# Slot comparisons in 16-bit numbers, a later table load, one low half on GpSimd and six idle products, in a fused attention and expert kernel

## The chip, the cores and the metric

The kernel runs on one core of one Trainium2 chip. The metric is the device time of one execution in microseconds (us). The engines are TensorE (PE in the profile, PEld for its weight loads), VectorE (DVE), ScalarE (ACT), GpSimd (POOL) and SyncE (SP).

## What is computed

The input is x (4, 512, 256). One post-norm layer follows: causal attention with 16 heads of width 16 and a rotation of q and k, then a mixture of 8 experts with top-2 routing. Cut to what matters:

```python
x = layernorm(x + attention(x))                  # B=4, T=512, E=256
logits = x @ router_w.T                          # 8 experts
top_w, top_i = top_k(softmax(logits), 2); top_w /= sum(top_w)
for e in range(8):
    gate, up = x @ ws[e, :512].T, x @ ws[e, 512:].T
    out += combine[:, e:e+1] * ((silu(gate) * up) @ w2s[e].T)
x = layernorm(x + out)
```

## The kernel before

**Attention.** It works on 16 units (block b of 512 tokens, group of 4 heads), software pipelined: a program step (b, k) has ten places n = 0 to 9, written (b, k, n) below. VectorE takes the row maxima of the scores (`reduces`, L877), ScalarE the exponentials (L724), TensorE scores (L1168), transposed scores (L1189, L1190) and products with the values (L1207). All order is written by hand: dictionaries say at which place (k, n) or (b, k, n) an engine does a piece of side work. Each engine runs its own list in order, with semaphores between them.

**Routing.** It is done once for each block of 512 tokens (r = 0 to 3), on VectorE, in `route(r, part)`. For r = 0 and 1 one part goes to each place in `ROUTE_AT`, two program blocks later. For r = 2 the parts go in lumps (`END_ROUTE_AT`) into the last attention steps, (4, 0) and (4, 1), and are followed by `early_table`, which makes the table of the first 17 expert tiles. For r = 3 they lie between expert tiles 4 and 11. After the ranks, each token has two slot numbers (`SLF`): the low 7 bits are the row of a slot in its tile of 128, the rest is the tile. Part 11 compares a count 0 to 127 with the row numbers and makes eight 128x128 one-hot matrices at once (`A16`, L975). Parts 12 and 13 make eight matrices that hold the token's value where the tile number fits (`B16`, L981, one instruction a matrix). TensorE multiplies them (`slots`, L1282) and part 14 adds the result to `ACC`. Part 15 decodes it to `TD` and releases GpSimd (`dec`).

**Weights in two halves.** The 32 units of expert weights are turned from 32 bits into a high and a low 16-bit half. ScalarE makes unit u's high half at `HIGH_AT` (L767) and signals `hi`. The low half is made by VectorE (`LOW_AT`, L1006) or by GpSimd (`POOL_LOW`, two instructions, L619 and L620). ScalarE's unit u waits for the low half of unit u-2. GpSimd does its units in program order and ends with the residual for block 3 (L606) and unit 22; then it waits for `dec`, picks three entries of the table (L666, `pick`) and starts three gathers (L676, `gather`).

**Experts.** 39 tiles of 128 slots follow. For a tile TensorE transposes the gathered rows (L1363, `rows_T`), multiplies for gate and up (L1371, six products of 512 columns each), transposes (L1390) and multiplies down (L1398). ScalarE copies the transposed rows (L826, `columns`) and applies Silu (L830). Between attention and tile 0 TensorE does `rows_T(0)`, the transposes `ao_T` of block 3 (L1235), then waits for all low halves (`lop`, `lo`) and starts `gate(0)`. In front of `columns(0)` ScalarE runs one Silu on a single number, which brings in the table (L822). Each finished tile is added to memory by GpSimd (L683), one after another. A last pass normalises the rows.

Of the kernel before, what the change touches and what calls it, by code (L numbers as in the profile page):

```python
# [25 lines left out]
F16 = mybir.dt.float16  # L26
I32 = mybir.dt.int32
U32 = mybir.dt.uint32
ALU = mybir.AluOpType
# [53 lines left out]
def block_kernel(nc, x, xT, w_attn, b_attn, w_proj, b_proj, router_wT, w1T, w2T, cos_sin, cf, cb, kones, tokid, unused, out):  # L83
    ctx = ExitStack()
    with ctx:
# [79 lines left out]
        SLF = sb("SLF", [P, TT, TOPK])  # L165
        S8, C8, V8, TL = (sb(n, [P, TT, TOPK]) for n in ("S8", "C8", "V8", "TL"))
        TF = sb("TF", [P, TT])
        DF = sb("DF", [P, 1])
        IO128 = sb("IO128", [P, P])
# [4 lines left out]
        SLI = sb("SLI", [P, TT, TOPK], I32)  # L174
        CODE, BIT = (sb(n, [P, NCOL], I32) for n in ("CODE", "BIT"))
# [262 lines left out]
        def early(b, k, n):  # L438
# [16 lines left out]
        LOGITS_AT, GATE_AT, RANKS_AT = (0, 1), (0, 6), (0, 9)  # L455
        ROUTE_AT = {(0, 2): 0, (0, 3): 1, (0, 4): 2, (0, 5): 3, (0, 6): 4, (0, 7): 5, (1, 0): 6, (1, 1): 7, (1, 2): 8, (1, 3): 9, (1, 4): 10,
                    (1, 5): 11, (1, 6): 12, (1, 7): 13, (2, 1): 14}
        SLOTS_AT = (2, 0)
# [9 lines left out]
        END_GATE_AT, END_RANKS_AT, END_COUNT_AT, END_SLOTS_AT, END_ROWS_AT = (0, 5), (0, 6), (0, 9), (1, 3), (0, 9)  # L468
        END_ROUTE_AT = {(0, 2): (0, 1), (0, 3): (2, 3), (0, 4): (4, 5), (0, 6): (6, 7), (0, 7): (8, 9), (0, 8): (10, 11, 12, 13), (1, 4): (14, 15)}

# [5 lines left out]
        POOL_LOW = {(2, 0): (0, 1), (2, 1): (2, 3), (2, 2): (4,), (2, 3): (6,), (3, 0): (8, 9), (3, 1): (10, 11), (3, 2): (12,), (3, 3): (14,),  # L476
                    (4, 0): (16, 18), (4, 1): (22,)}
        POOL_UNITS = sum(POOL_LOW.values(), ())
        LOW_AT = {(2, 2, 7): (5,), (2, 3, 7): (7,), (3, 2, 7): (13,), (3, 3, 7): (15,), (4, 0, 5): (17,), (4, 1, 1): (19, 20, 21),
                  (4, 1, 6): (23, 24, 25), (4, 1, 8): (26, 27), (4, 2, 1): (28,), (4, 2, 5): (29, 30, 31)}  # L480

# [236 lines left out]
        def _(act):  # L718
# [119 lines left out]

            columns(0)
            for h in range(2):  # L840
                ao_columns(B - 1, h, TB[h])
# [19 lines left out]
        def _(dve):  # L861
# [50 lines left out]
            def route(r, part):  # L912
# [47 lines left out]
                elif part == 9:  # L960
                    settle(dve, s["dve"], done["slot"])
                    link(dve.tensor_copy(SLI[:, :, :], SLF[:, :, :]))
                    link(dve.tensor_scalar(SLI[:, :, :], SLI[:, :, :], P - 1, None, ALU.bitwise_and))
                    done["row"] = mark(dve.tensor_copy(S8[:, :, :], SLI[:, :, :]))
                    settle(dve, s["dve"], done["first"])
                    dve.tensor_tensor(X1W[:, :, 1], X1W[:, :, 0], EX[:, :], ALU.mult).then_inc(s["wts"], 1)
                    done["count"] = mark(dve.tensor_reduce(MSUM[:, :], MC[:, :, :].rearrange("p n e -> p e n"), AX.X, ALU.add))
                elif part == 10:
                    settle(dve, s["dve"], done["count"])
                    dve.tensor_tensor(MRUN[:, :], MRUN[:, :], MSUM[:, :], ALU.add).then_inc(s["mrun"], 1)  # L970
                    settle(dve, s["dve"], done["row"])
                    dve.tensor_tensor(C8[:, :, :], SLF[:, :, :], S8[:, :, :], ALU.subtract)
                    done["value"] = mark(dve.scalar_tensor_tensor(V8[:, :, :], S8[:, :, :], -2.0, TL[:, :, :], ALU.mult, ALU.add))
                elif part == 11:
                    dve.tensor_tensor(A16[:, :, :], jidx.unsqueeze(1).broadcast_to([P, TT * TOPK, P]),  # L975
                                      S8[:, :, :].rearrange("p n k -> p (n k)").unsqueeze(2).broadcast_to([P, TT * TOPK, P]), ALU.is_equal)
                elif part in (12, 13):
                    settle(dve, s["dve"], done["value"])
                    column, value = (v[:, :, :].rearrange("p n k -> p (n k)") for v in (C8, V8))
                    for i in range((part - 12) * TT, (part - 11) * TT):  # L980
                        last = dve.tensor_scalar(B16[:, i, :], IO128[:, :], column[:, i:i + 1], value[:, i:i + 1], ALU.is_equal, ALU.mult)  # L981
                    if part == 13:
                        last.then_inc(s["ab"], 1)
                elif part == 14:
                    src = {B - 2: bank[1], B - 1: TB[0]}.get(r, MISC)[:, 0:P]
# [5 lines left out]
                    done["acc"] = mark(dve.tensor_tensor(ACC[:, 0:P], ACC[:, 0:P], SHIFT[:, :], ALU.add))  # L991
                elif part == 15:
# [77 lines left out]
            def step(b, k, tails=True, routing=True):  # L1070
                for n in range(NSG):
# [6 lines left out]
                    if routing and not last_steps(b) and (k, n) in ROUTE_AT:  # L1078
                        route(b - 2, ROUTE_AT[k, n])
                    if last_steps(b) and (k, n) in END_ROUTE_AT:  # L1080
# [8 lines left out]
            dve.tensor_copy(IDH[:, :], ident)  # L1089
            dve.tensor_scalar(IO128[:, :], jidx, float(P), None, ALU.mult)  # L1090
            dve.tensor_scalar(DF[:, :], DUMP[:, 0:1], 2.0, None, ALU.mult)
# [26 lines left out]
            for j in range(NTILES):  # L1118
# [18 lines left out]
                elif j == 5:  # L1137
                    for part in range(4, 6):
                        route(B - 1, part)
                elif j == 6:  # L1140
                    for part in range(6, 11):
                        route(B - 1, part)
                elif j == 7:
                    for part in range(11, 14):
                        route(B - 1, part)
                elif j == 8:
                    route(B - 1, 14)
                    late_table(0)
                elif 9 <= j < 13:
                    if j == 11:  # L1150
                        route(B - 1, 15)
                    late_table(j - 8)

        @block.tensor
        def _(pe):
# [399 lines left out]
```

## Time and profile before

| | |
|---|---|
| median of 3 runs | 523.9 us (523.81 to 527.15) |
| profiled execution | 523.54 us, of which the span is 521.4 us |
| mean granted TensorE clock | 0.936 |
| busy: PE, DVE, ACT, POOL | 85%, 59%, 52%, 43% of the span |

The span runs from the first to the last instruction of the profiled execution. The granted clock is a share of 2.4 GHz: 0.50 is 1.2 GHz. A timeline row begins with start and duration in us; merged rows give a count (x4). Square brackets tell how long the engine had been idle and what released it.

### The profile page before, as it was taken

The numbers are of one execution on the slowest core, as the hardware profiler recorded it, in microseconds if no ns is written. First come the engines' busy times: TensorE is split into PE (matmuls) and PEld (weight loads), VectorE is DVE, ScalarE is ACT, GpSimd is POOL, SyncE is SP. The second block draws the span as 40 slices with busy tenths as digits, with TensorE's granted clock in tenths as the row PEclk, the third lists the DMA queues.
The fourth block names the chain that finished last, engine by engine and source line by source line (L and its number), as shares of the span: only waits on it lengthen the run. The fifth ranks groups of instructions, "written<-read, shape, count | busy, mean of one in ns | idle before, by whom it ended". The sixth has DMA issues, their size and how long they took to land.

```text
span 521.4 us, 9268 instructions
## 1 busy us (share of the span) xinstructions
PE 441.9 (85%) x2920; PEld 269.4 (52%) x2920; DVE 309.5 (59%) x1108; ACT 273.4 (52%) x386; POOL 226.7 (43%) x314
## 2 busy tenths in 40 slices
PE   2999589899987899889936899999999999999900
PEld 0555224445553555445513567666667666666600
DVE  6275998877779887987697334465323332232224
ACT  0476349998867668665938334532333323323215
POOL 0000021112675567655844376554555655655322
PEclk9999759999999999989977799999999999999965
DMA  8378899222146324422320114343323333233164
GB/s 278 59 207 246 259 379 369 76 64 78 55 131 203 122 62 111 134 61 83 127 76 11 30 31 92 51 89 54 57 49 61 52 53 62 44 58 52 21 158 185
DMA packets 32976, 57.23 MB, mean 110 GB/s; under 512 B 5025, under 2 KB 23585, under 8 KB 31394
## 3 DMA queue, kind: packets, MB, share of 16 engines
q1 hardware_dynamic: 18306, 39.60, 23.8%
q0 software_dynamic: 7488, 10.27, 12.3%
q10 hardware_dynamic: 7136, 6.77, 4.3%
q8 instruction: 26, 0.43, 0.4%
q14 instruction: 20, 0.16, 0.1%
HBM read 38.64 MB, written 17.97 MB: 109 GB/s over the span
## 4 chain that ended last, share of the span: by engine, by line
PE 58%; DVE 23%; ACT 9%; DMA 4%; issue 4%; SPq 1%; ACTq 0%; DVEq 0%; POOLq 0%
PE PS L1371 20%; PE PS L1398 12%; DVE PS L877 8%; PE PS L1207 5%; PE PS L1168 4%; PE PS L1390 3%; PE PS L1242 3%; PE PS L1189 2%; DVE B L981 2%; ACT PT L724 2%; PE PS L416 2%; PE PS L1363 2%; DMA qk_parts<-W 2%; PE PS L1261 1%; DMA sum_rows<-PT,IDXA 1%
## 5 line engine op out<-in xcount | busy, mean ns | idle before, releaser
L877 DVE CUSTOM_DVE_ANT_0 PS<-PS,CB 128x512 f32<-128x512 f32 (+3 forms) x256 | 120.4, 514 | 29.8 <-PE PS L1168 28.7
L1371 PE MATMUL PS<-W,PT 128*128 x468 | 114.9, 382 | 1.9 <-ACT PT L826 1.6
L724 ACT ACTIVATE PT<-PS 128x1024 f32<-128x1024 f32 x80 | 81.3, 1022 | 36.3 <-PE PS L1190 35.7
L683 POOL DMA_INDIRECT sum_rows<-PT,IDXA x39 | 62.0, 1591 | 70.3 <-ACT PT L837 65.1
L1168 PE MATMUL PS<-KQ 96*128 96x512 bf16 (+3 forms) x256 | 66.9, 327 | 19.7 <-DVE MX L877 14.1
L1126 DVE SCALAR_TENSOR_TENSOR PT<-PS,CW,PT 128x512 f32<-128x512 f32 x39 | 29.3, 750 | 68.1 <-ACT PT L830 68.1
L1371 PEld LDWEIGHTS PS<-W,PT 128*128 128x128 f16 x468 | 44.4, 98 | 41.0 <-issue 4.0
L1189 PE MATMUL PS<-KQ 104*128 104x512 bf16 (+3 forms) x256 | 61.0, 310 | 1.1 <-ACT PT L724 1.1
L1132 DVE COPY PT<-PS 128x512 f32<-128x512 f32 x39 | 27.0, 691 | 52.3 <-PE PS L1390 52.3
L826 ACT ACTIVATE PT<-PS 128x512 f16<-128x512 f16 x39 | 23.3, 597 | 63.2 <-PE PS L1363 63.2
L837 ACT ACTIVATE PT<-PS,WS 128x256 f32<-128x256 f32 x39 | 18.5, 474 | 72.0 <-PE PS L1398 72.0
L581 POOL TENSOR_SCALAR NM<-MX 128x16 f32<-128x16 f32 x16 | 4.3, 268 | 118.8 <-DVE MX L877 118.6
L676 POOL DMA_INDIRECT KQ<-x_rows,IDXA x39 | 40.1, 1029 | 21.2 <-POOL IDXA L666 7.7
L1207 PE MATMUL PS<-PT,VA 128*32 128x256 f32 (+3 forms) x512 | 46.1, 456 | 2.8 <-ACT KQ L747 1.8
L1190 PE MATMUL PS<-CB 128*128 128x128 bf16 x256 | 48.4, 224 | 0.0
L1168 PEld LDWEIGHTS PS<-KQ 96*128 96x128 bf16 x256 | 19.5, 100 | 54.8 <-DVE MX L877 37.9
L1398 PE MATMUL PS<-KQ,PT 128*128 x156 | 40.1, 380 | 0.9 <-DVE PT L1132 0.9
L1398 PE MATMUL PS<-W,PT 128*128 x156 | 40.0, 379 | 0.0
L416 PE MATMUL PS<-W 128*128 128x512 f32 x64 | 30.5, 633 | 10.2 <-DVE W L351 10.2
L747 ACT ACTIVATE KQ<-PS 8x2048 bf16<-8x2048 bf16 x16 | 29.9, 1870 | 16.6 <-PE PS L1217 16.4
L877 DVE DVE_READ_ACCUMULATOR2_ANT MX<- 128x1 f32 x256 | 36.3, 142 | 0.0
L1189 PEld LDWEIGHTS PS<-KQ 104*128 104x128 bf16 x256 | 25.8, 101 | 17.2 <-ACT PT L724 4.2
(183 smaller groups left out, 740.9 us busy)
## 6 DMA issues: line engine op xcount, KB each, us to landing
W<-w1T SPq DMA_DIRECT2D x8, 1024.0 KB, 14.5
qk_parts<-W SPq DMA_DIRECT2D x32, 192.0 KB, 3.1
KQ<-qk_parts SPq DMA_DIRECT2D x32, 192.0 KB, 2.9
KQ<-qk_parts SPq DMA_DIRECT2D x64, 64.0 KB, 2.8
x_rows<-X1S ACTq DMA_DIRECT2D x4, 516.0 KB, 3.5
W<-xT SPq DMA_DIRECT2D x4, 512.0 KB, 6.8
KQ<-qk_parts SPq DMA_DIRECT2D x16, 128.0 KB, 2.9
sum_rows<-X ACTq DMA_DIRECT2D x4, 512.0 KB, 3.1
```

What stands on the lines that cost most here:

```text
L416: last = nc.tensor.matmul(bank[c], WR[:, k, c * P:(c + 1) * P], XTB[b][:, k, :], start=(k == 0), stop=(k == KC - 1))
L676: pool.indirect_dma_start(XGR[q], None, rows, bass.IndirectOffsetOnAxis(ap=IDXA[:, j, 0:1], axis=0)).then_inc(s_g[q], 16)
L683: pool.indirect_dma_start(acc_dram, bass.IndirectOffsetOnAxis(ap=IDXA[:, j, 0:1], axis=0), YS[j % TRIO], None, compute_op=ALU.add).then_in ...
L724: act.activation(PT[n][:, :], STb[slot_of(k, n)].rearrange("p a n -> p (a n)"), ACT.Exp).then_inc(s["exp"], 1)
L747: act.activation(Q[g][SK:SKM, :, :], maxb[SK:SKM, 0:T].unsqueeze(1).broadcast_to([MPARTS * GH, GH, T]), ACT.Copy).then_inc(s["qm"], 1)
L877: last = dve.tensor_tensor_reduce(src, src, maskS[:, TT * P - w:], 1.0, LOW, ALU.add, ALU.max, MX[p][:, h, i:i + 1])
L1168: last = mm(dst[:, at:at + w], Q[p][0:SK, h, i * P:(i + 1) * P], K[p][0:SK, h, 0:w], start=True, stop=True)
L1189: mm(dst[:, at:at + T - j * P], K[g][0:SKM, h, j * P:(j + 1) * P], Q[g][0:SKM, h, j * P:T], start=True, stop=False)
L1190: last = mm(dst[:, at:at + P], identb, maskT, start=False, stop=True)
L1207: last = mm(Ob[32 * h:32 * h + 32, j * P:T], VA[p][:, j, h, :], PT[gr][:, bk * T + at:bk * T + at + T - j * P], start=(j == 0), stop=(j == ...
L1371: last = mm(dst, XGT[j % TRIO][:, x_part, k, :], w1h[:, bass.ds(at, UNIT)], start=(k == x_part == w_part == 0), stop=(k == KC - 1 and x_pa ...
L1398: last = mm(YP[:, 0:E], HT[:, k, :], W2[k][:, bass.ds(e * E, E)], start=(k == 0), stop=(k == FF // P - 1))
```

## The change

- Routing parts are renumbered. `S8`, `C8`, `V8` (32-bit) go; `PLACE` (row and tile number, the latter now by a shift right of 7) and `VALUE` are 16-bit, and the count is a 16-bit copy `COUNT`.
- `A16` is made in two `tensor_tensor` comparisons of 4 matrices (512 elements a partition each), parts 11 and 12. `B16` is made in two such comparisons, parts 13 and 14, and two multiplications by `VALUE`, parts 15 and 16. In place of 1 + 8 instructions there are 6. `PLACE` and `VALUE` are read with a step of zero along the 128 elements of a matrix, `COUNT` with a step of one.
- For r = 0 and 1 these parts stand at (1, 5), (1, 6), (1, 7), (1, 8) and two at (1, 9); the earlier parts keep their places, but the count of the block (`MSUM`) and one weight move from part 9 to part 10.
- Unit 25's low half moves from VectorE to GpSimd, behind unit 22 and in front of the picks.
- The Silu on one number comes behind `columns(0)`.
- Six products of 512 columns, whose result nobody reads, stand on TensorE between `ao_T` and the waits in front of `gate(0)`.

```diff
-        ROUTE_AT = {..., (1, 5): 11, (1, 6): 12, (1, 7): 13, (2, 1): 14}
+        ROUTE_AT = {..., (1, 5): (11,), (1, 6): (12,), (1, 7): (13,), (1, 8): (14,), (1, 9): (15, 16), (2, 1): (17,)}
-        END_ROUTE_AT = {..., (0, 7): (8, 9), (0, 8): (10, 11, 12, 13), (1, 4): (14, 15)}
+        END_ROUTE_AT = {..., (0, 7): (8, 9), (0, 8): (10, 11, 12, 13, 14, 15, 16), (1, 4): (17, 18)}
-                    (4, 0): (16, 18), (4, 1): (22,)}
+                    (4, 0): (16, 18), (4, 1): (22, 25)}
-                  (4, 1, 6): (23, 24, 25), (4, 1, 8): (26, 27), ...}
+                  (4, 1, 6): (23, 24), (4, 1, 8): (26, 27), ...}
-            act.activation(EX0[:, :], ONE[:, :], ACT.Silu)
             columns(0)
+            act.activation(EX0[:, :], ONE[:, :], ACT.Silu)
                 elif part == 9:
-                    link(dve.tensor_copy(SLI[:, :, :], SLF[:, :, :]))
-                    link(dve.tensor_scalar(SLI[:, :, :], SLI[:, :, :], P - 1, None, ALU.bitwise_and))
-                    done["row"] = mark(dve.tensor_copy(S8[:, :, :], SLI[:, :, :]))
+                    link(dve.tensor_copy(SLI[:, :], SLF[:, :, :].rearrange("p n k -> p (n k)")))
+                    dve.tensor_scalar(PLI[:, 0, :], SLI[:, :], P - 1, None, ALU.bitwise_and)
+                    link(dve.tensor_scalar(PLI[:, 1, :], SLI[:, :], 7, None, ALU.arith_shift_right))
+                    done["place"] = mark(dve.tensor_copy(PLACE[:, :, :], PLI[:, :, :]))
...
-                elif part == 11:
-                    dve.tensor_tensor(A16[:, :, :], jidx.unsqueeze(1).broadcast_to([P, TT * TOPK, P]),
-                                      S8[:, :, :].rearrange("p n k -> p (n k)").unsqueeze(2).broadcast_to([P, TT * TOPK, P]), ALU.is_equal)
-                elif part in (12, 13):
...
-                        last = dve.tensor_scalar(B16[:, i, :], IO128[:, :], column[:, i:i + 1], value[:, i:i + 1], ALU.is_equal, ALU.mult)
+                elif part in (11, 12, 13, 14):
+                    side, i = (part - 11) // 2, slice((part - 11) % 2 * TT, (part - 11) % 2 * TT + TT)
+                    last = dve.tensor_tensor((A16, B16)[side][:, i, :], COUNT[:, :].unsqueeze(1).broadcast_to([P, TT, P]),
+                                             PLACE[:, side, i].unsqueeze(2).broadcast_to([P, TT, P]), ALU.is_equal)
+                    done["equal", part] = mark(last)
+                elif part in (15, 16):
+                    i = slice((part - 15) * TT, (part - 14) * TT)
+                    settle(dve, s["dve"], done["equal", part - 2])
                     settle(dve, s["dve"], done["value"])
+                    last = dve.tensor_tensor(B16[:, i, :], B16[:, i, :], VALUE[:, i].unsqueeze(2).broadcast_to([P, TT, P]), ALU.mult)
...
                 ao_T(r, h, (s["nrm"], NU), TB[h])
+            for n in range(6):
+                mm(bank[7], identb, maskS, start=True, stop=True)
             pe.wait_ge(s["lop"], len(POOL_UNITS))
```

## Rows read from the trace of the kernel before

**Rows 1.** Page, busy time of each engine over the whole span.

```profile
PE 441.9 (85%) x2920; PEld 269.4 (52%) x2920; DVE 309.5 (59%) x1108; ACT 273.4 (52%) x386; POOL 226.7 (43%) x314
```

**Rows 2.** Stretches: length, then busy PE, PEld, DVE, ACT, POOL, PEclk, DMA, GB/s.

```profile
155.00:176.00 21.00, 16.33 (x171) 8.79 (x168) 19.93 (x82) 13.24 (x16) 13.06 (x22) 1.00 0.71 220
209.00:230.00 21.00, 17.67 (x167) 8.96 (x165) 18.98 (x81) 12.38 (x14) 13.05 (x22) 0.92 0.37 114
262.00:275.00 13.00, 3.92 (x41) 1.85 (x41) 12.29 (x35) 4.46 (x7) 5.91 (x3) 0.71 0.14 48
```

**Rows 3.** Chain that ended last, 155 to 182 us: start, length, what.

```profile
164.57 1.08 DVE A L975
...
166.43 1.98 DVE B L981 x4
```

**Rows 4.** Timeline of DVE, 155 to 180 us: parts 12 and 13 of r = 0.

```profile
166.29 2.12 DVE L981 TENSOR_SCALAR B<-IO,C,V 128x128 f16<-128x128 f32 x4
...
169.06 1.11 DVE L981 TENSOR_SCALAR B<-IO,C,V 128x128 f16<-128x128 f32 x4
```

**Rows 5.** Timeline of POOL, 155 to 181 us.

```profile
167.18 1.15 POOL L620 TENSOR_TENSOR W<-WLO,W 128x512 f16<-128x512 f32 x1
```

**Rows 6.** Groups by line and form, whole span: busy us, mean ns, idle before.

```profile
L380 DVE TENSOR_TENSOR W<-W 128x512 f32<-128x512 f32 x16 | 11.1, 692 | 12.0 <-ACT W L315 12.0
...
L975 DVE TENSOR_TENSOR A<-CF,S 128x1024 f16<-128x1024 f32 x4 | 4.9, 1216 | 0.0
...
L346 DVE TENSOR_TENSOR W<-W 128x256 f32<-128x256 f32 x2 | 0.9, 426 | 2.5 <-DMA W<-w_attn 2.4
```

**Rows 7.** Timeline of DVE, 255 to 300 us: routing of r = 2.

```profile
258.02 1.09 DVE L939 TENSOR_TENSOR MC<-OH 128x32 bf16<-128x32 f32 x1
...
262.43 1.22 DVE L975 TENSOR_TENSOR A<-CF,S 128x1024 f16<-128x1024 f32 x1
263.57 5.77 DVE L981 TENSOR_SCALAR B<-IO,C,V 128x128 f16<-128x128 f32 x8
...
280.16 0.28 DVE L1000 TENSOR_SCALAR TD<-CODE 128x167 int32<-128x167 int32 x1
```

**Rows 8.** Timeline of POOL, 255 to 300 us.

```profile
257.91 1.15 POOL L620 TENSOR_TENSOR W<-WLO,W 128x512 f16<-128x512 f32 x1
262.67 2.41 POOL L619 TENSOR_SCALAR WLO<-W,SW 128x512 f32<-128x512 f32 x1 [3.60 <-ACT W L767]
265.16 1.15 POOL L620 TENSOR_TENSOR W<-WLO,W 128x512 f16<-128x512 f32 x1
266.39 2.35 POOL L606 TENSOR_TENSOR XB<-XB,BP 128x1024 f32<-128x1024 f32 x1
276.11 1.56 POOL L619 TENSOR_SCALAR WLO<-W,SW 128x512 f32<-128x512 f32 x1 [7.37 <-ACT W L767]
277.75 1.15 POOL L620 TENSOR_TENSOR W<-WLO,W 128x512 f16<-128x512 f32 x1
281.51 0.26 POOL L666 COPY IDXA<-TD 128x3 int32 x1 [2.60 <-issue]
...
283.85 1.25 POOL L676 DMA_INDIRECT KQ<-x_rows,IDXA  x1 [0.54 <-POOL IDXA L666]
```

**Rows 9.** Timeline of ACT, 255 to 300 us.

```profile
281.09 1.38 ACT L767 ACTIVATE W<-W,SW 128x512 f16<-128x512 f32 x2 [0.53 <-DVE W L1006]
...
288.06 1.28 ACT L822 ACT_TABLE_LOAD   x1
...
289.46 0.58 ACT L826 ACTIVATE PT<-PS 128x512 f16<-128x512 f16 x1
```

**Rows 10.** Timeline of PE, 255 to 300 us.

```profile
287.06 0.38 PE L1363 MATMUL PS<-IDH,KQ 128*128 128x128 f16 x4 [1.19 <-DMA KQ<-x_rows,IDXA]
287.28 1.31 PE L1235 MATMUL PS<-CF,AO 128*128 128x128 f32 x8
290.18 2.74 PE L1371 MATMUL PS<-W,PT 128*128 x6 [1.59 <-ACT PT L826]
...
295.71 1.46 PE L1371 MATMUL PS<-W,PT 128*128 x6
```

**Rows 11.** Stretches of 1 us, columns as in rows 2.

```profile
288.00:289.00 1.00, 0.59 (x3) 0.19 (x1) 0.87 (x3) 0.98 (x2) 0.89 (x3) 0.50 0.27 50
...
294.00:295.00 1.00, 1.00 (x4) 0.79 (x4) 0.00 (x0) 0.56 (x1) 0.00 (x0) 0.63 0.00 0
```

More of the change, by code:

```diff
@@ L165, in block_kernel @@
         SLF = sb("SLF", [P, TT, TOPK])
-        S8, C8, V8, TL = (sb(n, [P, TT, TOPK]) for n in ("S8", "C8", "V8", "TL"))
+        TL = sb("TL", [P, TT, TOPK])
+        PLACE = sb("PLACE", [P, 2, TT * TOPK], F16)
+        VALUE = sb("VALUE", [P, TT * TOPK], F16)
         TF = sb("TF", [P, TT])
         DF = sb("DF", [P, 1])
-        IO128 = sb("IO128", [P, P])
+        COUNT = sb("COUNT", [P, P], F16)
         A16 = sb("A16", [P, TT * TOPK, P], F16)
@@ L173, in block_kernel @@
         ACC = sb("ACC", [P, NCOL])
-        SLI = sb("SLI", [P, TT, TOPK], I32)
+        SLI = sb("SLI", [P, TT * TOPK], I32)
+        PLI = sb("PLI", [P, 2, TT * TOPK], I32)
         CODE, BIT = (sb(n, [P, NCOL], I32) for n in ("CODE", "BIT"))
@@ L961, in route @@
                     settle(dve, s["dve"], done["slot"])
-                    link(dve.tensor_copy(SLI[:, :, :], SLF[:, :, :]))
-                    link(dve.tensor_scalar(SLI[:, :, :], SLI[:, :, :], P - 1, None, ALU.bitwise_and))
-                    done["row"] = mark(dve.tensor_copy(S8[:, :, :], SLI[:, :, :]))
+                    link(dve.tensor_copy(SLI[:, :], SLF[:, :, :].rearrange("p n k -> p (n k)")))
+                    dve.tensor_scalar(PLI[:, 0, :], SLI[:, :], P - 1, None, ALU.bitwise_and)
+                    link(dve.tensor_scalar(PLI[:, 1, :], SLI[:, :], 7, None, ALU.arith_shift_right))
+                    done["place"] = mark(dve.tensor_copy(PLACE[:, :, :], PLI[:, :, :]))
+                elif part == 10:
                     settle(dve, s["dve"], done["first"])
@@ L967, in route @@
                     done["count"] = mark(dve.tensor_reduce(MSUM[:, :], MC[:, :, :].rearrange("p n e -> p e n"), AX.X, ALU.add))
-                elif part == 10:
+                    settle(dve, s["dve"], done["place"])
+                    done["value"] = mark(dve.scalar_tensor_tensor(VALUE[:, :], PLACE[:, 0, :], -2.0, TL[:, :, :].rearrange("p n k -> p (n k)"),
+                                                                  ALU.mult, ALU.add))
                     settle(dve, s["dve"], done["count"])
@@ L970, in route @@
                     dve.tensor_tensor(MRUN[:, :], MRUN[:, :], MSUM[:, :], ALU.add).then_inc(s["mrun"], 1)
-                    settle(dve, s["dve"], done["row"])
-                    dve.tensor_tensor(C8[:, :, :], SLF[:, :, :], S8[:, :, :], ALU.subtract)
-                    done["value"] = mark(dve.scalar_tensor_tensor(V8[:, :, :], S8[:, :, :], -2.0, TL[:, :, :], ALU.mult, ALU.add))
-                elif part == 11:
-                    dve.tensor_tensor(A16[:, :, :], jidx.unsqueeze(1).broadcast_to([P, TT * TOPK, P]),
-                                      S8[:, :, :].rearrange("p n k -> p (n k)").unsqueeze(2).broadcast_to([P, TT * TOPK, P]), ALU.is_equal)
-                elif part in (12, 13):
+                elif part in (11, 12, 13, 14):
[6 more added lines that the diff above has]
+                    settle(dve, s["dve"], done["equal", part - 2])
@@ L978, in route @@
                     settle(dve, s["dve"], done["value"])
-                    column, value = (v[:, :, :].rearrange("p n k -> p (n k)") for v in (C8, V8))
-                    for i in range((part - 12) * TT, (part - 11) * TT):
-                        last = dve.tensor_scalar(B16[:, i, :], IO128[:, :], column[:, i:i + 1], value[:, i:i + 1], ALU.is_equal, ALU.mult)
-                    if part == 13:
+                    last = dve.tensor_tensor(B16[:, i, :], B16[:, i, :], VALUE[:, i].unsqueeze(2).broadcast_to([P, TT, P]), ALU.mult)
@@ L983, in route @@
+                    if part == 16:
                         last.then_inc(s["ab"], 1)
-                elif part == 14:
+                elif part == 17:
                     src = {B - 2: bank[1], B - 1: TB[0]}.get(r, MISC)[:, 0:P]
@@ L991, in route @@
                     done["acc"] = mark(dve.tensor_tensor(ACC[:, 0:P], ACC[:, 0:P], SHIFT[:, :], ALU.add))
-                elif part == 15:
+                elif part == 18:
                     settle(dve, s["dve"], done["acc"])
@@ L1078, in step @@
                     if routing and not last_steps(b) and (k, n) in ROUTE_AT:
-                        route(b - 2, ROUTE_AT[k, n])
+                        for part in ROUTE_AT[k, n]:
+                            route(b - 2, part)
                     if last_steps(b) and (k, n) in END_ROUTE_AT:
@@ L1089, in _ @@
             dve.tensor_copy(IDH[:, :], ident)
-            dve.tensor_scalar(IO128[:, :], jidx, float(P), None, ALU.mult)
+            dve.tensor_copy(COUNT[:, :], jidx)
             dve.tensor_scalar(DF[:, :], DUMP[:, 0:1], 2.0, None, ALU.mult)
@@ L1143, in _ @@
                 elif j == 7:
-                    for part in range(11, 14):
+                    for part in range(11, 17):
                         route(B - 1, part)
                 elif j == 8:
-                    route(B - 1, 14)
+                    route(B - 1, 17)
                     late_table(0)
@@ L1150, in _ @@
                     if j == 11:
-                        route(B - 1, 15)
+                        route(B - 1, 18)
                     late_table(j - 8)
```

8 lines of the change are left out of this document (4 added, 4 removed).

## The prediction

> **What bounds the kernel now.** The page first: TensorE is busy 85% of the span, VectorE 59%, GpSimd 43% [rows 1]. That mean hides three regimes, so I read stretches. The 231 us of expert tiles are TensorE's and the change hardly enters them. In the two stretches that hold routing for r = 0 and 1, VectorE is busy 19.93 and 18.98 of 21.00 us and TensorE 16.33 and 17.67; in the stretch 262 to 275 us VectorE is busy 12.29 of 13.00 and TensorE 3.92 [rows 2]. The chain of waits says the same: the one-hot comparisons of r = 0 lie on it, 1.08 us of L975 and 1.98 us of L981 [rows 3]. So VectorE's time for the comparisons counts in full in three of the four blocks. The last stretch, from 280 us to the first gate, is a hand-over between engines, and I read it engine by engine.
>
> **Comparisons, quiet.** Before: one L975 lasts 1216 ns for 1024 elements; L380, the same kind of instruction with 512, lasts 692 [rows 6]. 524 ns for 512 more makes 1.02 ns an element, and some 0.08 us of an instruction lies under its neighbour (L975 begins at 262.43, L981 at 263.57 [rows 7]). So L975 costs 1.14 us, and four quiet L981 cost about 1.03 (1.11 less that overlap [rows 4]). The sum is 1.14 + 2 x 1.03 = 3.20 us a block. After: six `tensor_tensor` of 512 elements. Nothing in the trace is a 16-bit pair with a zero step. Bounds: full rate, 692 ns, 0.61 spaced; twice the rate, the price of 256 elements, 426 ns [rows 6], 0.35 spaced. That is 3.66 or 2.1 us a block, +0.46 or -1.1. I take full rate, because L975 does the same comparison with the same zero-step operand and writes 16 bits already, and it pays 1.02 ns an element. The small instructions of parts 9 and 10 change by one removed and one added: nothing.
>
> The Trainium skill (VectorE: DVE Perf Modes, What auto-detection actually checks) gives a `tensor_tensor` two results a cycle if all tensors are 16-bit with a step of one; by that the block would cost 2.1 us. The Vector Engine (DVE) Microarchitecture Reference, section 5.1, has the exception: one element read again and again as either source of such an instruction ran at the single rate. By that it costs 3.66. No row here has such an operand, so this is the largest doubt of the forecast.
>
> **Comparisons, with GpSimd beside them.** Four L981 took 2.12 us at 166.29 and 1.11 at 169.06 [rows 4]. The first four ran into GpSimd's L620, 167.18 to 168.33 [rows 5]. `tensor_tensor` is exposed too: L939, 32 elements, took 1.09 us from 258.02, in front of the end of L620 at 259.06 [rows 7, 8]. So the new form doesn't escape. For r = 0 the four single places shift: by my replay with 0.61 us each, part 13 starts near 167.3 and meets the same L620, +1.0, as much as before. Then the block costs 0.5 more than before. If it slips past, it costs 0.5 less. More likely met than missed, for r = 1 as for r = 0: I take **+0.25 each**, from -0.5 to +0.6. The other ops on TensorE wait for `ab` at (2, 0); parts 15 and 16 end just in front of that, with nothing to spare.
>
> **r = 2.** Before, L975 and eight L981 run from 262.43 to 269.26, 6.83 us for 3.20 of work: 3.6 us go to L619, L620 and L606 [rows 7, 8]. I replay it: part 11 to 263.0; L619 reads, part 12 ends at 264.1 and 13 at 264.7; L620 comes in front of 14, which ends at 266.35; L606 has then been waiting and goes first, to 268.7; 15 and 16 end at 269.9. That is **+0.5**. If VectorE gets in front of L606, about -1.8; if every GpSimd instruction goes first, +1.9. All of it reaches ScalarE and TensorE, because the low halves of units 19 to 21 stand behind `early_table` in VectorE's list. For r = 3, beside expert tile 7, +0.4 us of VectorE's work is covered by TensorE's products: nothing, at most 0.1.
>
> **Unit 25 on GpSimd.** What is queued behind it is the point: picks, gathers, `rows_T(0)`. Before, GpSimd waits for `dec`, whose last instruction ends at 280.44 [rows 7], picks at 281.51 and gathers at 283.85 [rows 8]; the rows are there at 287.06 [rows 10]. After, GpSimd must wait for unit 25's high half, the first of the two at 281.09, done near 281.8 [rows 9], and then needs 1.56 and 1.15 us with a gap of 0.08 [rows 8]: 281.9 to 284.7. The picks are released at 284.7 in place of 280.44, **+4.2 us**, and `rows_T(0)` moves to 291.3. ScalarE's unit 27 now waits for GpSimd as well, until 284.7, and everything behind it moves 1.35 us; that is less and is hidden. VectorE is spared 0.75 us, where it isn't the last.
>
> **Table load.** Before, 1.28 us from 288.06, and `columns(0)` behind it at 289.46 [rows 9]. Alone this edit would win 1.4 us. With the rows at 291.3 ScalarE waits for them in either order, so it wins nothing. The load then lies beside the six products. **0.**
>
> **Six products.** Six products of 512 columns are what a gate is: 2.74 us at the low clock, 1.46 at the high [rows 10]. `ao_T` takes 1.31 us at the low clock [rows 10] and ends near 292.8; the products last to 295.4. Without them the gate could start at 292.4 plus the end of `ao_T`, so they delay it by 2.5. In return: the granted clock was 0.50 at 288 and went up at 294.6 [rows 11], 4.4 us after TensorE began unbroken work at 290.18. After, it begins at 291.3 and the same lag gives 295.7. Before, 4.4 us at half speed did 2.2 us worth of real work by 294.6. After, 0.3 us at half speed have done 0.15 by 295.7, and the missing 2.05 end at 297.8. That is **+3.1** for unit 25, table load and products together; +2.3 if the clock rises 1.7 us earlier, +4.3 if it rises 2.4 later.
>
> **Sum.** 2 x 0.25 + 0.5 + 3.1 = +4.1 us on the profiled execution's 523.54, or **527.6 us**. The median, 523.9, is 0.4 above that; I go by the profiled one.
>
> **Rivals.** *Double rate.* The comparisons run at 0.35 us each. Each of r = 0 and 1 saves 1.1 quiet, and 2.2 where its parts get past L620: -1.7 on average. For r = 2 all six are done by 264.9, but `early_table` then meets L620 and L606, so about -2.0 is left. With +3.1 at the gate: -2.3, 521.3 us. For: every operand is 16-bit. Against: the zero step, and the price of L975.
>
> *The gathers are not late.* If GpSimd's unit 25 costs the rows no time (the high half earlier than I read, or rows that land faster when fewer wait), the gate is set by `columns(0)` at 288.6 and by the products, which end near 291; the clock would have risen by 292 or 293. That gives about -0.7 there, and with +1.0 for the comparisons 523.8 us. Against: 281.09 stands behind two exponentials in ScalarE's list, and 284.7 is plain addition.
>
> *All contention against it, clock late.* Place: L619, L620 and L606 in the block of r = 2. They take their turn in front of a VectorE instruction each time: +1.9 there, +0.6 twice, +4.3 at the gate: +7.4, 530.9 us. It decides from the point where GpSimd's instruction is asked for first each time. For: 3.6 us were lost that way before. Against: only in the last block did that happen three times.
>
> *The change does nothing.* It can't be ruled in: the order on GpSimd and TensorE does change.
>
> **Chances.** Forecast 0.58, double rate 0.20, gathers not late 0.10, all contention 0.12. Within 1% (5.2 us) is about what a measurement of this kernel can tell from no change. The forecast case passes +5.2 with one chance in five, the fourth case always; double rate passes -5.2 hardly ever. So faster 0.03, same 0.73, slower 0.24. The range is 521.0 to 530.0: it leaves out half of the last case and the lower end of double rate, under 2 in 10.
>
> **What the next profile would show.** The comparisons as six of some 690 ns (or 420). L981's group gone, and VectorE blocked behind L620 once more in the blocks of r = 0 and 1. GpSimd's unit 25 from 282 to 285 and the first gather 4 us later, near 288. A table load beside six idle products. `gate(0)` near 296 at mostly full clock, against 290.18. I would be wrong if the rate is double, if the first gather starts within 2 us of 283.85, or if the clock is already high when the six products begin.

## The result and the profile after

The changed kernel took 528.2 us (median of 9 runs, 526.28 to 531.62) against 523.9 us (9 runs) for the kernel before. The ratio is 1.0061, with a 95% interval of 1.0036 to 1.0086. That is 3.2 us more and inside the 1% that I had called no change. The profiled execution took 527.61 us with a span of 525.5 us; the one before took 523.54 and 521.4. I read the two traces against each other stage by stage, from marks that both have (start of a named instruction to start of another):

| stage | before | after | difference |
|---|---|---|---|
| start to the routing of r = 0 | 158.62 | 159.19 | +0.57 |
| routing r = 0 to routing r = 2 | 101.91 | 101.23 | -0.68 |
| routing r = 2, to its last count `NF` | 8.73 | 8.96 | +0.23 |
| `NF` to `columns` of tile 5 (holds first gather, gate, tile 0) | 47.52 | 50.69 | **+3.17** |
| tile 5 to tile 12 (holds routing of r = 3) | 38.58 | 39.00 | +0.42 |
| tile 12 to the end of the span | 166.05 | 166.42 | +0.37 |

The sum is +4.08 us, which is the difference of the spans. The first and the last row hold nothing that was edited. The stretch in front of the routing took from 158.05 to 163.67 us in the traces of kernels that are alike there, a spread of 5.6 us, so below I compare stages and not spans.

The page, busy time of each engine; it answers to [rows 1]:

```profile
PE 443.1 (84%) x2925; PEld 270.2 (51%) x2926; DVE 309.9 (59%) x1095; ACT 273.6 (52%) x386; POOL 229.8 (44%) x316
```

The means have hardly moved, GpSimd's apart (+3.1 us: unit 25 and longer conflicts). They say nothing about why the kernel is slower.

Groups by line and form; count, then busy us, mean ns of one, idle before. These answer to L975 and L981 of [rows 3, 6, 7]:

```profile
L986 DVE TENSOR_TENSOR B<-B,VALUE 128x512 f16<-128x512 f16 x8 | 8.3, 1071 | 0.0
...
L979 DVE TENSOR_TENSOR B<-COUNT,PLACE 128x512 f16<-128x512 f16 x8 | 6.9, 880 | 0.0
...
L979 DVE TENSOR_TENSOR A<-COUNT,PLACE 128x512 f16<-128x512 f16 x8 | 5.3, 683 | 0.0
...
L1288 PE MATMUL PS<-B,A 128*128 128x128 f16 x32 | 2.8, 240 | 7.5 <-DVE B L986 7.5
```

The first three are the same kind of work on 512 elements. The comparison into A is undisturbed: 683 ns, the single rate. The other two rows are the same instruction with waiting inside it, and the mean of eight hides which of the eight waited. The last row is the reader: TensorE's 32 products of the one-hot matrices wait 7.5 us in all for B, where they waited 4.6 before (L1282, 240 ns each then too).

Stretches, columns as in [rows 2]:

```profile
155.00:176.00 21.00, 18.31 (x174) 9.10 (x166) 19.95 (x80) 13.04 (x16) 13.78 (x21) 0.92 0.67 205
209.00:230.00 21.00, 16.73 (x173) 8.96 (x170) 19.95 (x79) 13.02 (x17) 13.77 (x22) 1.00 0.38 118
262.00:275.00 13.00, 3.82 (x41) 1.76 (x33) 12.39 (x30) 4.23 (x7) 6.18 (x3) 0.73 0.13 46
```

VectorE is as full as before in the two routing stretches, 19.95 of 21.00 us. The dip of the granted clock has moved from the second stretch into the first.

VectorE, timeline of r = 0; it answers to [rows 3, 4]:

```profile
165.31 0.69 DVE L979 TENSOR_TENSOR A<-COUNT,PLACE 128x512 f16<-128x512 f16 x1
...
167.96 1.27 DVE L979 TENSOR_TENSOR B<-COUNT,PLACE 128x512 f16<-128x512 f16 x1
...
171.21 1.30 DVE L986 TENSOR_TENSOR B<-B,VALUE 128x512 f16<-128x512 f16 x2
```

GpSimd, timeline of the same stretch; it answers to [rows 5]:

```profile
167.53 1.15 POOL L623 TENSOR_TENSOR W<-WLO,W 128x512 f16<-128x512 f32 x1
```

Part 13 takes 1.27 us in place of 0.68, and it ends 0.55 us behind the end of L623 at 168.68: it did hardly any work until GpSimd was through.

VectorE in the block of r = 2; it answers to [rows 7]:

```profile
262.24 1.28 DVE L979 TENSOR_TENSOR A<-COUNT,PLACE 128x512 f16<-128x512 f16 x2
263.44 1.70 DVE L979 TENSOR_TENSOR B<-COUNT,PLACE 128x512 f16<-128x512 f16 x2
265.07 4.39 DVE L986 TENSOR_TENSOR B<-B,VALUE 128x512 f16<-128x512 f16 x2
```

GpSimd from 262 to 289 us; it answers to [rows 8]:

```profile
262.56 2.31 POOL L622 TENSOR_SCALAR WLO<-W,SW 128x512 f32<-128x512 f32 x1 [3.59 <-ACT W L770]
264.96 1.20 POOL L623 TENSOR_TENSOR W<-WLO,W 128x512 f16<-128x512 f32 x1
266.23 2.67 POOL L609 TENSOR_TENSOR XB<-XB,BP 128x1024 f32<-128x1024 f32 x1
...
282.11 1.56 POOL L622 TENSOR_SCALAR WLO<-W,SW 128x512 f32<-128x512 f32 x1 [3.08 <-ACT W L770]
283.76 1.16 POOL L623 TENSOR_TENSOR W<-WLO,W 128x512 f16<-128x512 f32 x1
285.89 1.54 POOL L669 COPY IDXA<-TD 128x3 int32 x3 [0.98 <-POOL W L623]
288.23 1.25 POOL L679 DMA_INDIRECT KQ<-x_rows,IDXA  x1 [0.80 <-POOL IDXA L669]
```

Two things are to be seen. The two multiplications of the r = 2 block take 4.39 us for 1.3 us of work: they stand against L623 and L609, one after the other. And unit 25 (L622 at 282.11, L623 at 283.76) stands in front of the picks, so the first gather starts at 288.23, where it was 283.85.

ScalarE; it answers to [rows 9]:

```profile
292.04 0.60 ACT L827 ACTIVATE PT<-PS 128x512 f16<-128x512 f16 x1 [2.33 <-PE PS L1369]
292.65 1.28 ACT L841 ACT_TABLE_LOAD   x1
```

TensorE; it answers to [rows 10]:

```profile
291.41 0.59 PE L1369 MATMUL PS<-IDH,KQ 128*128 128x128 f16 x4 [3.88 <-DMA KQ<-x_rows,IDXA]
291.79 1.92 PE L1241 MATMUL PS<-CF,AO 128*128 128x128 f32 x8
293.93 1.94 PE L1414 MATMUL PS<-CB 128*128 128x512 bf16 x5 [0.22 <-issue]
295.71 1.46 PE L1377 MATMUL PS<-W,PT 128*128 x6
```

`columns(0)` is done at 292.6 and `ao_T` at 293.7. The gate begins at 295.7: the idle products (L1414; the record of one of the six is missing) stand in front of it. The table load is beside them and delays nobody.

Stretches of 1 us; they answer to [rows 11]:

```profile
294.00:295.00 1.00, 1.00 (x3) 0.38 (x3) 0.00 (x0) 1.00 (x3) 0.00 (x0) 0.50 0.53 132
295.00:296.00 1.00, 1.00 (x5) 0.42 (x4) 0.00 (x0) 0.12 (x1) 0.00 (x0) 0.83 0.01 0
```

The clock goes from 0.50 to 1.00 near 295.3, so the gate runs in 1.46 us. Before it took 2.74.

### The profile page after: what moved, and what is told of

It is laid out like the page before. It is cut to its first block, busy times and chain, and to the rows that moved or that the text cites. A ratio compares the mean times of both kernels' runs of the same rounds, so it can differ in the third digit from the quotient of the medians.

```text
span 525.5 us, 9277 instructions
## 1 busy us (share of the span) xinstructions
PE 443.1 (84%) x2925; PEld 270.2 (51%) x2926; DVE 309.9 (59%) x1095; ACT 273.6 (52%) x386; POOL 229.8 (44%) x316
## 4 chain that ended last, share of the span: by engine, by line
PE 57%; DVE 22%; ACT 8%; DMA 5%; issue 4%; SPq 2%; POOL 1%; POOLq 0%; ACTq 0%; DVEq 0%
PE PS L1377 19%; PE PS L1404 12%; DVE PS L879 8%; PE PS L1213 5%; PE PS L1174 4%; PE PS L1396 3%; PE PS L1248 3%; PE PS L1195 2%; PE PS L419 2%; DMA qk_parts<-W 2%; PE PS L1369 2%; ACT PT L727 2%; DMA sum_rows<-PT,IDXA 1%; PE PS L1267 1%; DVE MX L879 1%
## 5 line engine op out<-in xcount | busy, mean ns | idle before, releaser
L1132 DVE SCALAR_TENSOR_TENSOR PT<-PS,CW,PT 128x512 f32<-128x512 f32 x39 | 29.2, 750 | 68.3 <-ACT PT L831 68.3
L622 POOL TENSOR_SCALAR WLO<-W,SW 128x512 f32<-128x512 f32 x16 | 25.8, 1614 | 23.4 <-ACT W L770 23.4
```

## Experiments

Times are medians, and a ratio is to the kernel before, measured beside it on the same chip. "Tile 0" is the time from `NF` of r = 2 to the first transpose of tile 0's hidden values (L1390 before, L1396 after), the mark at which the first tile is through its gates: 29.48 us before, 32.65 after. "The gate starts" means its first product, which began 20.92 us behind `NF` before and 26.33 after.

### One part of the change at a time

**Comparisons alone.** The kernel before with the whole 16-bit routing of the change; units, table load and products as before.

> The kernel before with the 16-bit comparisons alone. By my sum (single rate, 0.61 us each, and the same collisions with GpSimd) 0.3 to 0.5 us more in each of the blocks of r = 0, 1 and 2: +0.8 to +1.5 us in all, the first gate moved by as much as the block of r = 2 begins and ends later. By the rival that the comparisons save time and something else hid it: -1 us or better.

524.66 us, ratio 0.999 (0.996 to 1.002). The blocks of r = 0 and r = 1 took 14.94 us each, against 14.72 and 15.77; that of r = 2 took 7.23 against 7.07 from `MRUN` to `NF`; tiles 5 to 12 took 39.00 against 38.58. The new comparisons cost VectorE more time, and in the block of r = 0 TensorE sees it at the product of the one-hot matrices:

```profile
171.96 0.61 PE L1289 MATMUL PS<-B,A 128*128 128x128 f16 x8 [1.56 <-DVE B L987]
```

TensorE waits 1.56 us for part 16. That is one of the waits that make up the 7.5 us of the changed kernel. I had written that parts 15 and 16 end "with nothing to spare"; they end too late.

The interval runs from 2.0 us less to 0.9 us more, so of the +0.8 to +1.5 that I had expected all but the lowest part is excluded.

The gain of 0.83 us at r = 1 is no faster instruction. The old block has a hole of some 1.7 us on TensorE, while VectorE stands behind GpSimd, and a spell of unbroken work on TensorE behind that. It took 14.7 us where the clock stayed high there, and 15.8 to 16.05 where the granted clock fell to 0.50 for 3 us or more behind the hole (r = 1 before, 223 to 226 us; r = 0 with the late table alone; both blocks with unit 25 alone). The new form took 14.93 to 14.95, with a dip in it (165 to 169 us after, 218 to 222 in this kernel) or without, where the dip fell in front of TensorE's wait for part 16, a place where VectorE was the bound. One block of it had the dip later and took 15.12 (r = 1 with the throw-away instructions below). Which block has the dip changed from trace to trace, but in each of the six traces with the old form at least one of the two had it. The two blocks together took 30.48 to 31.97 us there, and 29.87 to 30.07 in the five with the new form. So a gain of at least 0.4 us is in every pair of traces; how large it is changes with the dips.

The +0.42 in tiles 5 to 12 is all between the `columns` of tiles 9 and 10. VectorE and TensorE there, in the kernel before (the first two rows) and in the changed kernel:

```profile
342.02 0.75 DVE L1126 SCALAR_TENSOR_TENSOR PT<-PS,CW,PT 128x512 f32<-128x512 f32 x1
342.96 0.63 PE L1390 MATMUL PS<-CF,PT 128*128 128x128 f32 x4
...
345.74 0.74 DVE L1132 SCALAR_TENSOR_TENSOR PT<-PS,CW,PT 128x512 f32<-128x512 f32 x1
346.53 0.66 PE L1396 MATMUL PS<-CF,PT 128*128 128x128 f32 x4
```

Directly behind the comparisons VectorE multiplies gate and up of a tile (L1126, now L1132), and TensorE's transposes need that product. It starts 0.43 us later than before, counted from VectorE's copy in front of the comparisons. The transposes began 0.19 us behind its end and now begin 0.05 behind it. So the longer comparisons reach TensorE there; that this makes the whole 0.42 is read from the rows, and no run isolates it.

**Table load alone.**

```diff
-            act.activation(EX0[:, :], ONE[:, :], ACT.Silu)
             columns(0)
+            act.activation(EX0[:, :], ONE[:, :], ACT.Silu)
```

> The kernel before with the table load behind the first columns alone. The load and its Silu (1.4 us between 288.06 and 289.56) go from in front of the first columns; gate(0) starts near 289.0 in place of 290.2, held by the low halves: -1.0 to -1.4 us, perhaps 0.5 less if the granted clock rises at the same time as before. The rival, that the load only moves to another wait (the transposed columns of block 3, or Silu of tile 0): 0.

525.4 us, ratio 1.000 (0.997 to 1.003). `columns(0)` came earlier (19.15 us behind `NF`, against 20.20), but the gate did not: 21.13 against 20.92. Tile 0 was at 29.98 against 29.48, for here the clock rose later behind the start of the gate (5.1 us, against 4.6). The chain that ended last, 283 to 302 us (start, length, what), says why:

```profile
288.53 0.58 PE PS L1363 x4
289.12 1.71 PE PS L1235 x8
290.82 1.09 issue
291.91 2.74 PE PS L1371 x6
```

`columns(0)` ended at 290.5 and the last low half at 290.8. Then 1.09 us of "issue", in which TensorE waited for nothing that the profile shows. In TensorE's list, between the wait for the low halves and the gate, it reads the number of tile 0's expert from memory into registers.

**That read in front of the wait.** To the late table load, this is added:

```diff
+            e_first = expert(0)
             pe.wait_ge(s["lop"], len(POOL_UNITS))
...
-                e = expert(j)
+                e = expert(j) if j else e_first
```

> The kernel before with the table load behind the first columns, and TensorE's read of tile 0's expert number moved in front of its wait for the low halves. With the table load alone, gate(0) began 1.1 us after the last low half and 1.4 us after the columns, with nothing on record in between. Theory: that gap is the read of the number, which stands behind the wait. Then gate(0) starts within 0.2 us of the later of columns and last low half, 1.0 to 1.3 us earlier than in the kernel before, measured from the start of the first table. Rival: the gap is TensorE's own restart after a wait, and stays 1.1 us.

524.63 us, ratio 0.996 (0.993 to 0.999). The gate starts 19.78 us behind `NF`, 1.14 earlier than before, and what releases it is now the last low half:

```profile
292.39 1.47 PE L1371 MATMUL PS<-W,PT 128*128 x6 [0.75 <-DVE W L1006]
```

So the table load did stand in front of the gate, and behind it stood a second cost of nearly its size. Tile 0 came 3.3 us earlier in this trace, and 2.2 of those are not the edit: here the granted clock was 1.00 from 286 us on, so the gate took 1.47 and not 2.74. Why it stayed high is not settled.

**Six products alone.** The six idle products, in the kernel before.

> The kernel before with the six idle products alone. They start at 288.6 behind ao_T and end near 291.0 at the low clock, so gate(0) starts 0.9 us later than 290.2. If the granted clock rises at the same moment as before (294.6), +0.4 us in all. If it rises one step earlier, because TensorE isn't idle from 288.6 to 290.2, the gate and the projection behind it run at the high clock: -1.4 us. The rival, that they fill time in which TensorE waits anyway: 0 or better.

526.12 us, ratio 1.000 (0.997 to 1.003). The gate starts 1.50 us later and tile 0 is at 29.38, against 29.48. What they delay, they give back, and no more.

**Unit 25 alone.**

```diff
-                    (4, 0): (16, 18), (4, 1): (22,)}
+                    (4, 0): (16, 18), (4, 1): (22, 25)}
-                  (4, 1, 6): (23, 24, 25), (4, 1, 8): (26, 27), ...}
+                  (4, 1, 6): (23, 24), (4, 1, 8): (26, 27), ...}
```

> The kernel before with unit 25's low half on GpSimd alone. The first gather starts 4.2 to 4.4 us later (near 288.1), rows_T(0) near 291.3. The table load is hidden in that wait, ao_T ends near 292.9 and gate(0) starts there, 2.7 us later than before; with the clock rising 4.4 us after TensorE's start at 291.3 the net is +1.9 us (+1.5 to +2.7). The rival, that GpSimd has time to spare and VectorE's 0.75 us are won: -0.7 to 0.

528.08 us, ratio 1.0053 (1.0028 to 1.0079): nearly the whole of the change's 1.0061. The first gather starts 18.85 us behind `NF` against 14.59, +4.26; the gate is 3.2 later and tile 0 2.34 later.

### Which effect of unit 25, and what the products do

**Gathers late, nothing else.** Unit 25 stays on VectorE. GpSimd waits for the same high half and then does two scratch instructions of the same forms, whose result nobody reads, in front of the picks.

```diff
             lows(B, 1)
+            pool.wait_ge(s["hi"], 26)
+            link(pool.tensor_scalar(WLO[:, :], WLO[:, :], SW[:, :], None, ALU.mult))
+            link(pool.tensor_tensor(WLO[:, :], WLO[:, :], WLO[:, :], ALU.subtract))
```

> The kernel before, in which GpSimd waits for unit 25's high half and then does two instructions of the same size on its scratch tile, in front of the picks; unit 25's low half stays on VectorE, so ScalarE waits for nothing new. Theory (the gathers carry the cost of unit 25): gathers and rows_T(0) 4.2 us later, gate(0) 2.7 to 3.0 later, tile 0's transposes 2.0 to 2.6 us later, as with unit 25 moved. Rival (ScalarE's unit 27, which waits for GpSimd, carries it): gathers late, but tile 0 within 0.7 us of the kernel before.

529.99 us, ratio 1.0086 (1.0058 to 1.0115). The scratch pair took 3.7 us, so the first gather is 5.15 late, the gate 4.1 and tile 0 2.22. That tile 0 is no later than with unit 25 alone, though the gate is, is the clock's doing: it rose 2.8 us behind the start of `rows_T(0)` and not 4.9. ScalarE and VectorE have here what they had before. So the cost of unit 25 is that of the picks and gathers behind it; its effect on ScalarE's unit 27, the rival place for it, isn't needed to explain anything.

**The change without its six products.**

```diff
-            for n in range(6):
-                mm(bank[7], identb, maskS, start=True, stop=True)
```

> The changed kernel without the six idle products. Theory: gate(0) starts 2.5 us earlier than in the changed kernel, at the end of ao_T, but at the low clock, and tile 0's transposes come 0.5 to 1.0 us earlier than in the changed kernel. Rival (the products pay for themselves by the clock): 0 or later.

528.11 us, ratio 1.003 (0.9999 to 1.0062). The gate starts 24.14 behind `NF` against 26.33, 2.2 earlier, at the low clock (2.77 us). Tile 0 is 0.56 earlier, 32.09 against 32.65. In the changed kernel's trace the products delay the gate by 2.2, give 1.6 back and lose 0.6. Whether the medians show that is not certain: the two ratios' intervals overlap.

### The rate of the comparisons

**Six throw-away instructions by themselves.** At the head of VectorE's list, in the kernel with the comparisons alone; the results aren't used.

```diff
+            link(dve.tensor_tensor(A16[:, 0:TT, :], step1, step1, ALU.is_equal))
+            link(dve.tensor_tensor(A16[:, 0:TT, :], step1, step0, ALU.is_equal))
+            link(dve.tensor_tensor(A16[:, 0:TT, :], long1, long0, ALU.is_equal))
...
```

> The kernel before with the 16-bit comparisons and, once at the start on VectorE, a few extra comparisons whose results are thrown away: 512 elements of 16 bits with both inputs at a step of one; the same with a zero-step second input; the same in 32 bits with a zero-step input; a comparison against two pointer scalars of 128 elements from 16 bits and from 32 bits; a comparison with constants of 512 elements of 16 bits. Theory (the zero step costs the rate, not the type): 420 ns or less for the first, 690 for the second and third. Rival (both inputs in SBUF hold the rate): 690 for all three. The pointer form: 340 ns in 32 bits, and no more than 340 in 16.

529.36 us, one execution. VectorE's timeline; GpSimd does nothing at that time:

```profile
60.97 0.42 DVE L1103 TENSOR_TENSOR A<-COUNT 128x512 f16<-128x512 f16 x1
61.43 0.69 DVE L1104 TENSOR_TENSOR A<-COUNT 128x512 f16<-128x512 f16 x1
62.16 0.69 DVE L1105 TENSOR_TENSOR A<-CF 128x512 f16<-128x512 f32 x1
62.89 0.32 DVE L1106 TENSOR_SCALAR A<-COUNT,CF 128x128 f16<-128x128 f16 x1
63.24 0.35 DVE L1107 TENSOR_SCALAR A<-CF 128x128 f16<-128x128 f32 x1
63.62 0.29 DVE L1108 TENSOR_SCALAR A<-COUNT 128x512 f16<-128x512 f16 x1
```

The first three write the same 512 elements. Both sources 16-bit with a step of one: 0.42 us. The second source with a step of zero: 0.69. The same in 32 bits: 0.69. So the step decides and the 16 bits alone buy nothing. The profile's row prints the same form for the first two; the step is seen only in the code. The next two are the old form of B on a 16-bit and a 32-bit count: 0.32 and 0.35. The last compares with two constants: 512 elements in 0.29.

The Trainium skill (Vector Engine (DVE) Microarchitecture Reference, section 5.1) states the single rate for one element read again and again as either source of a two-source instruction on 2-byte operands, and the row agrees. Here my prediction misread the pages: it put this as an exception to the rule in VectorE: DVE Perf Modes, What auto-detection actually checks, of the Trainium skill. That rule wants a step of one in every tensor, which a step of zero is not, so both passages speak for the single rate, and neither for 2.1 us a block.

**Comparisons with no zero step in the innermost place.** The kernel with the comparisons alone, its matrices stored with the four of a group innermost. The broadcast of `PLACE` and `VALUE` then lies on the outer dimension, and its innermost step is one. TensorE reads a matrix with a step of four elements.

```diff
-        COUNT = sb("COUNT", [P, P], F16)
-        A16 = sb("A16", [P, TT * TOPK, P], F16)
+        COUNT = sb("COUNT", [P, P, TT], F16)
+        A16 = sb("A16", [P, TOPK, P, TT], F16)
...
-        dve.tensor_tensor((A16, B16)[side][:, i, :], COUNT[:, :].unsqueeze(1).broadcast_to([P, TT, P]),
-                          PLACE[:, side, i].unsqueeze(2).broadcast_to([P, TT, P]), ALU.is_equal)
+        dve.tensor_tensor((A16, B16)[side][:, (part - 11) % 2, :, :], COUNT[:, :, :],
+                          PLACE[:, side, i].unsqueeze(1).broadcast_to([P, P, TT]), ALU.is_equal)
```

> The 16-bit comparisons alone, but in a layout in which both inputs have a step of one: the four matrices of an instruction interleave, the count is stored four times, TensorE reads them with a step of four elements. Theory (double rate at step one, collisions with GpSimd as before): the six instructions take some 420 ns, 0.34 us apart, in place of 690 and 0.61. The blocks of r = 0 and 1 come out 1.0 to 1.6 us shorter than the 14.9 us of the zero-step form, the block of r = 2 about 2 us shorter; in all -3.5 to -5 us against the zero-step form and -4 to -5 against the kernel before, if TensorE reads the strided matrices at no more than 0.5 us extra a block. Rival: TensorE becomes the bound of these blocks and the step of four slows it, then -1 us or less.

519.39 us, ratio 0.988 (0.984 to 0.993). Groups by line and form:

```profile
L1289 PE MATMUL PS<-B,A 128*128 128x128 f16 x32 | 4.4, 295 | 1.7 <-DVE B L987 1.6
...
L980 DVE TENSOR_TENSOR A<-COUNT,PLACE 128x512 f16<-128x512 f16 x8 | 3.3, 434 | 0.0
...
L987 DVE TENSOR_TENSOR B<-B,VALUE 128x512 f16<-128x512 f16 x8 | 3.1, 425 | 0.0
```

434 ns in place of 683, and 425 in place of 1071. The 1071 holds waits for GpSimd: undisturbed, in the block of r = 0, two took 1.30 us. TensorE pays 295 ns a product for the strided read where it had 240, 1.6 us more in all, and waits for B 1.7 us in place of 7.5. The blocks of r = 0 and 1 take 13.58 us each, and no clock dip is in them. In the block of r = 2, `NF` comes 2.52 us behind `MRUN` in place of 7.07. VectorE right behind it:

```profile
262.51 1.05 DVE L1018 TENSOR_TENSOR GE<-NF,CF 128x120 f32<-128x120 f32 x1
...
263.92 2.02 DVE L1021 TENSOR_TENSOR G<-CF,FT 128x64 f32<-128x64 f32 x1
```

and GpSimd at that time:

```profile
262.08 1.35 POOL L623 TENSOR_TENSOR W<-WLO,W 128x512 f16<-128x512 f32 x1
263.51 2.35 POOL L609 TENSOR_TENSOR XB<-XB,BP 128x1024 f32<-128x1024 f32 x1
```

In the changed kernel they take 0.28 and 0.22 us. They have two sources and now meet what the comparisons met before: 2.6 of the 4.55 us go again (`NF` to first gather 17.16 against 14.59), and 2.0 stay. L1018 ends 0.13 us behind the end of L623, and L1021 0.08 behind that of L609, so both had waited for the whole of GpSimd's instruction. SBUF — State Buffer, Who interferes with whom, of the Trainium skill says that a VectorE instruction with two inputs in SBUF contends with a GpSimd instruction that reads SBUF; this trace agrees. Beside GpSimd's `tensor_scalar` the wait was not whole: in the changed kernel part 12 ran in its quiet 0.68 us, from 262.84, in the midst of L622 (262.56 to 264.87).

### Versions that take what pays

**Table load late, expert read early, 16-bit comparisons as in the change.** Unit 25 on VectorE and no products.

> 16-bit comparisons as in the change, the table load late, the expert number read in front of the waits; unit 25 stays on VectorE, no idle products. Against the kernel before: comparisons -0.5 to -1.5 us (blocks of r = 0 and 1), gate(0) 1.1 us earlier: -1.5 to -2.5 us. Rival: the gains overlap in the granted clock, 0 to -1.

523.67 us, ratio 0.9946 (0.9922 to 0.9971). The gate starts 19.78 us behind `NF`, as with the read in front of the wait and the late table load alone.

**The same with the step-one comparisons.**

> As the last, with the step-one layout of the comparisons: a further 3 to 4 us if that layout gives what is expected of it, -5 to -7 us against the kernel before.

516.5 us, ratio 0.9817 (0.978 to 0.986), against 525.65 for the kernel before. It is the fastest by median and beats both kernels: 1.8% below the one and about 2.4% below the other, the latter from two ratios to the same kernel, 0.9817 / 1.0061. The two gains add up: 0.988 x 0.9946 = 0.983.

**And unit 29's low half on VectorE one place earlier.** `LOW_AT` gets `(4, 2, 1): (28, 29), (4, 2, 5): (30, 31)`, for the gate now waits for the last low half.

> As the last, with the low half of unit 29 in front of the last normalisation on VectorE rather than behind it, so that units 31 and the last low half come earlier: gate(0) a further 0.3 to 0.5 us earlier. Rival: the normalisation, and with it ao_T, moves 0.5 us later, and nothing is won.

517.29 us, ratio 0.985 (0.980 to 0.989). From `NF` to the gate it took 22.48 us against 22.32: nothing won.

## Why the prediction was right, and where it was not

The time was right, 527.6 against 528.2 (and 527.61 in the profiled execution). Part of that is luck: the sum of +4.1 was made of one large term that held and smaller ones that did not, and +0.94 us of the difference between the traces lies in stages nobody edited. I had +1.0 for the comparisons and +3.1 for the rest; the edited stages gave nothing and +3.17, and the +0.94 filled the place of the +1.0.

- **The rate of the comparisons.** Predicted 692 ns, measured 683. The throw-away instructions show why: the zero step, as argued from L975. The doubt that I called the largest came from the misreading told there. Double rate, the rival, was wrong for this code and right for the layout with a step of one, which took 1.2% or some 6.3 us from the kernel before; the rival had 5.4.
- **+0.25 each for r = 0 and 1.** Part 13 met L623 as the replay had it. r = 0 came at +0.22. r = 1 came at -0.83, and that step was wrong: the block before held a clock dip on top of TensorE's hole, which I had read as a mean clock of 0.92 and not looked into. As one block or both had it in every trace of the old form, the term for the two should have been below zero.
- **+0.5 for r = 2.** Measured +0.15 from `MRUN` to `NF`, +0.23 with what lies ahead of it. VectorE met GpSimd's three instructions once each, as in the replay, but part 14 got in front of L623, so that part 15 waited for L623 and only part 16 for L609. One part was left behind L609 and not two: the end came at 269.46 and not 269.9. The term was oversized.
- **Nothing, at most 0.1, for r = 3.** Measured +0.42 in tiles 5 to 12, in this kernel and with the comparisons alone (39.00 against 38.58). The cover was not whole. I took VectorE's share of the tile stages for idle time, and by the rows shown with the comparisons alone the product that TensorE's transposes wait for had only 0.19 us to spare.
- **Comparisons in all.** I had +1.0. The stages give -0.68 + 0.23 + 0.42, nothing, and the kernel with the comparisons alone has a ratio of 0.999.
- **Unit 25: gathers +4.2 late.** Measured +4.4 in the traces, +4.26 from `NF`. This step carried the forecast. That late gathers alone cost as much shows that the place was right too. The rival of gathers that are not late is out.
- **Table load: 0 in the change, 1.4 alone.** The 0 holds. The 1.4 was wrong: alone, the gate came 0.2 and tile 0 0.5 later in its trace, at a ratio of 1.000. The step that failed is that I looked for what is late next only on ScalarE. Next were the last low half and the read of the expert's number behind its wait, 1.09 us.
- **Products: delay of 2.5, a clock that rises after the same lag.** The delay was 2.2. I had taken 1.31 us as the price of `ao_T` at the low clock; but the granted clock was 0.96 from 287 to 288, so about half of that row ran at the high one, and at 0.50 it takes 1.92. The clock then rose under the products, which made up for it. I had the rise at 295.7, it came near 295.3, 3.9 us after TensorE began at 291.41. Before it was 4.6 behind the start of the gate at 290.18; counted from `rows_T(0)` it was 5.4 without the products, 5.9 with the products alone, 4.9 with unit 25 alone and 2.8 with late gathers alone. So the lag is not a constant and my 4.4 was good by chance.
- **+3.1 for the three together.** Measured +3.17 at tile 0 and at tile 5. Unit 25 alone makes +2.35 of it, the products about +0.5.
- **All contention against it.** Not seen: in the block of r = 2 VectorE met all three of GpSimd's instructions, but each only once, and lost 0.15 us against the form before and not 1.9; the stage with the gate lost 3.17 and not 4.3.

The rest of the verdict is in the experiments: of four edits one costs the time (unit 25), one costs nothing and hides a gain (the table load), one gives back what it takes, or loses 0.6 (the products, in one pair of traces), and the fourth, the comparisons, fails to gain because of a step of zero.

## What to carry to other kernels

Before work is moved to an engine that seems free, read what stands behind the new place in that engine's list: GpSimd was 43% busy, and 2.7 us of work in front of the first picks cost the kernel 0.5%. A type of 16 bits made a `tensor_tensor` no faster here while its second source was read with an innermost step of zero; laying the data out so that the broadcast is on an outer dimension gave 1.2% here, and the reader of the new layout paid little for it. When a wait is taken away and the time stays, look in the chain of waits for "issue" right behind the next release: a read into registers behind a semaphore can be moved in front of it.

## What the runs showed of the hardware that I had not expected

- TensorE's read of one number into registers, behind a wait: 1.09 us in which no engine shows anything, nearly as much as the table load that had covered it (1.28).
- The granted clock in the routing blocks fell to 0.50 for 3 to 6 us in one block or the other, or both, from trace to trace of kernels that are alike there. It cost the old form 1.1 to 1.3 us (14.7 to between 15.8 and 16.05), the form of the change nothing or 0.2, and the step-one form 0.6 in the one of its traces that had it (14.21 against 13.58). The 1 us slices of the stretch tell it; the mean over 21 us hides it.
- A product of two 16-bit matrices of 128x128, both read with a step of four elements, costs TensorE 295 ns against 240; eight in a row take 1.10 us against 0.61.
- Waking the clock with idle products bought nothing to speak of: between -0.1 us (alone) and +0.56 (in the change) at tile 0.
